# An audio-tower layer on eight cores: token projection of the first batch in split fp32r passes, a shorter warm-up, and batches 1 to 3 and the weight casts re-ordered

### Which function is being tuned?

```python
def tok(X, W, b):            # X: (32, 256, 256); row 0 of each batch is the readout
    readout, other = X[:, :1, :], X[:, 1:, :]
    W1, W2 = W[:256], W[256:]
    return gelu(other @ W1 + readout @ W2 + b)        # exact gelu
def attn(x):                 # 16 heads of 64, S = 255
    q, k, v = split_heads(x @ qkv_w.T)
    scores = q @ k.T * 64 ** -0.5 + emb_weight[rel_buckets(S)]
    return merge_heads(softmax(scores) @ v) @ o_w.T
def ffn(x):                  # integer weights, scaled by 1/127
    return (silu(x @ wg.T) * (x @ wu.T)) @ wd.T
h = tok(x)
h = h + attn(layernorm(h))
h = h + ffn(layernorm(h))    # float32 throughout
```

### What does the change do?

Batch 0's token projection becomes three fp32r passes for each block: its token block is split by GpSimd (high) and VectorE (low), the first token weight by ScalarE and VectorE. The readout rows are split too and kept as a high and a low row in one 128-row operand, so that the picking matmul of every batch is one fp32r matmul instead of one in fp32. The warm-up becomes 16 fp32r matmuls of 256 columns, and four more stand before and four behind batch 0's tokens. The bias matmul moves ahead of batch 0's tokens. Batches 1 to 3 stay in fp32; all of batch 3 now stands before the first queries and keys. The loads are ordered anew (all token blocks first, then three weight loads, then bias windows between the weights). Of the weight pieces six instead of ten are split before step 0; pieces 6 to 11 are split in steps 0 to 2, and the integer pieces' high halves in steps 3 to 8. The values of the second half of batch 0's first block are made one or two steps later.

```diff
--- before.py
+++ after.py
...
@@ -129,16 +130,22 @@
             w1 = sb("w1", [P, KD, D], F32, early)
             w2 = sb("w2", [P, KD, D], F32, early)
             hot_sb = sb("hot_sb", [BUCKETS, REL], F32, early)
-            r_sb = sb("r_sb", [B, D], F32, early)
             b_row = sb("b_row", [1, D], F32, early)
             rt = sb("rt", [P, KD, B], F32, early)
             emb_sb = sb("emb_sb", [BUCKETS, H], F32, early)
             ones_row = sb("ones_row", [1, P], F32, early)
-            warm = sb("warm", [P, P], F32, early)
+            warm = sb("warm", [P, D], F32R, early)
+            w1_hi = sb("w1_hi", [P, KD, D], F32R, early)
+            w1_lo = sb("w1_lo", [P, KD, D], F32R, early)
+            r_rows = sb("r_rows", [P, D], F32R, early)
+            pick = sb("pick", [P, B], F32R, early)
             ones_col = sb("ones_col", [P, 1], F32, early)
             table = sb("table", [1, 2], F32, early)
             lo_sums = sb("lo_sums", [P, 16], F32, early)
             lo_sum = sb("lo_sum", [1, 1], F32, early)
+            with ExitStack() as until_tokens:
+                x_hi = sb("x_hi", [P, TT, KD * P], F32R, until_tokens)
+                x_lo = sb("x_lo", [P, TT, KD * P], F32R, until_tokens)
             squares = sb("squares", [P, F], F32, early)
         hnT = sb("hnT", [P, 2, KD, T], F32R)
         gated = sb("gated", [P, GATED, T])
@@ -155,7 +162,7 @@
         V_GROUP = ((1, 0), (0, 0), (0, 1), (1, 1))
 
 
-        WARM_UP = 8
+        WARM_UP = 16
         LAST_PAIR = (B - 1, PAIRS - 1)
 
         GU_BANK = (7, 3, 7, 7, 3, 7)
@@ -198,13 +205,11 @@
             return sum(k <= n for k in POOL_PIECES)
 
 
-        HI_BEFORE_GELU, HI_BEFORE_STEPS = (6, 7, 8, 9), ()
-        HI_AT = {0: (10,), 1: (11, 12,), 2: (13,), 4: (14, 15,)}
-        LO_BEFORE_STEPS = (6, 7, 8, 9)
-        LO_AT = {0: (10,), 1: (11,), 4: (16, 17,), 5: (18,), 7: (19,), 8: (20,), 9: (21,)}
-        POOL_LO_AT = {2: (12,), 3: (13,), 6: (14,), 8: (15,)}
-        INT_HI_EARLY = (16, 17)
-        INT_HI_AT = {0: (18,), 1: (19,), 5: (20,), 7: (21,)}
+        HI_AT = {0: (6, 7, 8,), 1: (9, 10, 11,), 2: (12, 13,), 4: (14, 15,)}
+        LO_AT = {0: (6, 7,), 1: (8, 9, 10,), 2: (11,), 4: (16,), 5: (17,), 6: (18,), 7: (19,), 8: (20,),
+                 9: (21,)}
+        POOL_LO_AT = {2: (12,), 3: (13,), 5: (14,), 7: (15,)}
+        INT_HI_AT = {3: (16,), 4: (17,), 5: (18,), 6: (19,), 7: (20,), 8: (21,)}
 
         w1_in = sem("w1_in")
         hot_in = sem("hot_in")
...
@@ -328,27 +336,27 @@
                     sp.dma_start(out[batch, EVEN:S, :], rows[EVEN - P:S - P, 1, :]).then_inc(out_free, 16)
 
                 sp.dma_start(w2[:], tok_w[D:2 * D, :].rearrange("(k p) n -> p k n", p=P)).then_inc(r_in, 16)
-                load_x(0)
                 sp.dma_start(w1[:], tok_w[0:D, :].rearrange("(k p) n -> p k n", p=P)).then_inc(w1_in, 16)
-                load_weights(0)
-                load_x(1)
-                load_weights(1)
-                load_x(3)
-                load_x(2)
-                load_weights(4)
-                load_weights(2)
-                load_weights(3)
-                load_weights(5)
-                load_weights(7)
+                for batch in range(B):
+                    load_x(batch)
+                for j in range(3):
+                    load_weights(j)
                 sp.wait_ge(rel_stored, 16)
                 load_bias(0)
+                load_weights(3)
+                load_weights(4)
+                load_bias(1)
+                load_weights(5)
+                load_weights(6)
+                load_bias(2)
+                load_bias(3)
+                load_weights(7)
+                load_bias(4)
                 load_weights(8)
-                load_weights(6)
-                load_bias(1)
+                load_bias(5)
                 load_weights(9)
-                load_bias(2)
-                for g in range(3, PAIRS):
-                    load_bias(g)
+                load_bias(6)
+                load_bias(7)
                 for batch in range(B):
                     store(batch)
                 sp.wait_ge(out_free, 48 * B)
@@ -364,7 +372,14 @@
                                    base=0, pattern=[[-1, P]], channel_multiplier=1).then_inc(consts, 1)
                 pool.memset(minus_half[:], -0.5).then_inc(consts, 1)
                 pool.memset(prob[:], 0.0).then_inc(consts, 1)
-                pool.wait_ge(consts, 7)
+                pool.memset(r_rows[:].bitcast(F32), 0.0).then_inc(consts, 1)
+                pool.memset(pick[:].bitcast(F32), 0.0).then_inc(consts, 1)
+                pool.wait_ge(consts, 9)
+
+                def x_high():
+                    pool.wait_ge(x_in[0], 16)
+                    for t in range(TT):
+                        pool.tensor_copy(x_hi[:, t, :], xt[:, 0, t, :]).then_inc(x_split_hi, 1)
 
                 def piece_low(n):
                     loaded, hi, lo, _, _, _ = pieces[n]
@@ -413,10 +428,8 @@
                     pool.wait_ge(piece_in[j], 16)
                     pool.tensor_copy(hi, loaded).then_inc(int_hi, 1)
 
+                x_high()
                 layer_rstd(0, 0)
-                for n in INT_HI_EARLY:
-                    integer_high(n)
-
                 def step(G, i, g, prev, nxt):
                     if g == 4 and prev:
                         normalise(1, i - 1)
@@ -475,21 +488,35 @@
 
 
                 def tokens(batch, tiles=range(TT)):
-                    pe.wait_ge(x_in[batch], 16)
+                    if batch == 0:
+                        pe.wait_ge(w1_split_lo, 1)
                     for t in tiles:
                         dst = ps[:, tok_bank(batch, t), t * D:(t + 1) * D]
-                        for k in range(KD):
-                            pe.matmul(dst, xt[:, batch, t, k * P:(k + 1) * P], w1[:, k, :],
-                                      start=(k == 0), stop=False)
+                        if batch == 0:
+                            pe.wait_ge(x_split_lo, t + 1)
+                            split_mm(dst, lambda a, k: (x_hi, x_lo)[a][:, t, k * P:(k + 1) * P],
+                                     lambda b, k: (w1_hi, w1_lo)[b][:, k, :], range(KD), stop=False)
+                        else:
+                            pe.wait_ge(x_in[batch], 16)
+                            for k in range(KD):
+                                pe.matmul(dst, xt[:, batch, t, k * P:(k + 1) * P], w1[:, k, :],
+                                          start=(k == 0), stop=False)
                         if batch == 0 and t == 0:
-                            pe.wait_ge(r_out, 1)
-                        pe.matmul(dst, ident[0:B, batch:batch + 1].broadcast_to([B, P]), r_sb[:],
+                            pe.wait_ge(r_lo, 1)
+                            pe.wait_ge(picked, 2)
+                        pe.matmul(dst, pick[:, batch:batch + 1].broadcast_to([P, P]), r_rows[:],
                                   start=False, stop=True).then_inc(tok_mm, 1)
 
 
                 def keep_busy(n, bank=bank_qk):
                     for _ in range(n):
                         pe.matmul(ps[:, bank, 0:P], ident[:], ident[:], start=True, stop=True)
+
+
+                def keep_warm(n, width=D):
+                    for _ in range(n):
+                        pe.matmul(ps[:, bank_qk, 0:width], warm[:, 0:P], warm[:, 0:width],
+                                  start=True, stop=True)
 
 
                 def norm_transposed(n, batch):
...
@@ -633,8 +659,6 @@
                         if g == 2 and 2 <= i < B:
                             pe.wait_ge(biased, count(H, i, 2))
                             down(i - 2, has_lo)
-                        if G == 2:
-                            values(0, 3)
                         if g == 4 and 0 < i < B:
                             pe.wait_ge(biased, count(H, i, 6))
                             values(i, 3)
@@ -679,9 +703,12 @@
                             pe.wait_ge(gated_done, count(MT, i - 1, 4))
 
                     def late():
-                        if G == 1:
-                            pe.wait_ge(v_lo, count(4, 0, 0))
+                        if G == 2:
+                            pe.wait_ge(v_lo, count(4, 0, 1))
                             values(0, 2)
+                        if G == 3:
+                            pe.wait_ge(v_lo, count(4, 0, 2))
+                            values(0, 3)
                         if g == 2 and 0 < i < B:
                             pe.wait_ge(v_lo, count(4, i, 1))
                             values(i, 2)
@@ -755,22 +782,22 @@
                     down(B - 1, has_lo)
 
                 pe.wait_ge(warm_set, 1)
-                for _ in range(WARM_UP):
-                    pe.matmul(ps[:, bank_qk, 0:P], warm[:], warm[:], start=True, stop=True)
+                keep_warm(WARM_UP)
                 pe.wait_ge(r_in, 48)
-                pe.wait_ge(consts, 5)
+                pe.wait_ge(consts, 9)
                 readouts()
```

(90 more changed lines are left out.)

### What does the profiler show before the change?

The page is one execution under the profiler, slowest core; times in us unless marked ns, Lnnn a source line. Parts: engine busy times, 40 slices in busy tenths (PEclk is TensorE's granted clock), DMA queues, the critical chain, the costliest instruction groups (busy, mean ns, idle before and its releaser), DMA issues.

```text
span 271.4 us, 6160 instructions; the slowest of 8 cores (264.1 to 271.4 us)
## 1 busy us (share of the span) xinstructions
PE 251.4 (93%) x2258; PEld 221.9 (82%) x2258; DVE 207.6 (76%) x630; ACT 180.4 (66%) x497; POOL 152.8 (56%) x190
## 2 busy tenths in 40 slices
PE   8799998986789979999999999999999999888893
PEld 5445776976788879899999998999999999778793
DVE  0070467889978999988977999989778999877561
ACT  2132487777896887778876667788775778884060
POOL 3011212679677746996665469957546676573142
PEclk9655599999999999999999999999999999999999
DMA  5895999200000000000000000000001000000001
GB/s 132 230 308 166 247 249 271 82 0 0 2 0 4 1 4 2 0 2 1 2 0 2 17 26 4 0 2 0 2 0 42 1 4 2 0 4 0 20 21 43
DMA packets 8938, 12.85 MB, mean 47 GB/s; under 512 B 925, under 2 KB 6346, under 8 KB 8906
## 3 DMA queue, kind: packets, MB, share of 16 engines
q1 hardware_dynamic: 8504, 12.32, 16.4%
q10 hardware_dynamic: 402, 0.11, 0.3%
HBM read 11.34 MB, written 1.08 MB: 46 GB/s over the span
## 4 chain that ended last, share of the span: by engine, by line
PE 63%; DVE 15%; ACT 11%; issue 5%; DMA 2%; POOL 1%; SPq 0%; POOLq 0%; DVEq 0%; ACTq 0%
PE ps L464 35%; PE ps L563 7%; PE ps L534 7%; ACT prob L834 6%; PE ps L482 5%; PE ps L551 4%; DVE prob L1046 4%; PE ps L486 3%; DMA w<-tok_w 2%; DVE pT L1054 2%; DVE qk L1022 2%; PE ps L499 1%; ACT qk L820 1%; DVE heads L1082 1%; DVE heads L1084 1%
## 5 line engine op out<-in xcount | busy, mean ns | idle before, releaser
L394 POOL TENSOR_TENSOR prob<-prob,inv 128x510 f32<-128x510 f32 x63 | 64.3, 1039 | 48.1 <-DVE inv L1060 47.9
L834 ACT ACTIVATE prob<-prob,neg_top 128x255 f32<-128x255 f32 x128 | 63.5, 500 | 6.5 <-DVE neg_top L1046 6.4
L841 ACT ACTIVATE pT<-ps 128x512 fp32r<-128x512 f32 x64 | 34.8, 596 | 31.0 <-PE ps L551 31.0
L1046 DVE CUSTOM_DVE_ANT_0 prob<-ps,bias 128x255 f32<-128x255 f32 x128 | 47.3, 419 | 5.0 <-PE ps L534 4.1
L464 PE MATMUL ps<-xnT,wqk_hi 128*128 128x256 f32 x256 | 49.2, 291 | 0.6 <-DVE qk L1022 0.6
L563 PE MATMUL ps<-pT,v 128*128 128x256 f32 x256 | 39.1, 289 | 8.6 <-DVE pT L1054 8.4
L563 PEld LDWEIGHTS ps<-pT,v 128*128 128x128 f32 x256 | 33.8, 189 | 11.6 <-DVE pT L1054 10.2
L464 PEld LDWEIGHTS ps<-xnT,wqk_hi 128*128 128x128 f32 x256 | 40.2, 192 | 3.1 <-DVE qk L1022 1.0
L1054 DVE TENSOR_TENSOR pT<-ps,pT 128x512 fp32r<-128x512 f32 x64 | 41.6, 683 | 0.1
L464 PE MATMUL ps<-xnT,wqk_lo 128*128 128x256 f32 x128 | 36.3, 283 | 0.0
L534 PE MATMUL ps<-qk 64*128 64x256 f32 x384 | 31.4, 296 | 0.0
(11 more groups left out here) (106 smaller groups left out, 473.4 us busy)
## 6 DMA issues: line engine op xcount, KB each, us to landing
bias<-bias_rows SPq DMA_DIRECT2D x8, 384.0 KB, 12.2
wqk_raw<-w_qk SPq DMA_DIRECT2D x4, 512.0 KB, 11.1
xt<-x_cols SPq DMA_DIRECT2D x4, 256.0 KB, 9.4
wv_raw<-w_v SPq DMA_DIRECT2D x2, 512.0 KB, 12.4
wo_raw<-w_o SPq DMA_DIRECT2D x1, 1024.0 KB, 12.0
wg_raw<-w_gate SPq DMA_DIRECT2D x1, 768.0 KB, 14.2
wu_raw<-w_up SPq DMA_DIRECT2D x1, 768.0 KB, 8.0
wd_raw<-w_down SPq DMA_DIRECT2D x1, 768.0 KB, 15.1
```

The lines of the kernel that those rows point to most:

```text
L394: pool.tensor_tensor(pr, pr, by, ALU.mult).then_inc(prob_done, 1)
L834: ex = act.activation(pr, pr, ACT.Exp, bias=neg_top[:, g % 2, hh, t:t + 1], scale=-1.0, accum_out=total[:, g % 2, hh, t:t + 1])
L841: act.activation(transposed(0, half), transposed_in(half), ACT.Copy).then_inc(pT_hi, 1)
L1046: ins = dve.tensor_tensor_reduce(prob[:, g % 2, hh, t, 0:S], ps[:, bank_s[hh], t * T:t * T + S], falling(2 * g + hh, WINDOW - 1 - b0), 1.0 ...
```

### How long did it take before?

| what | before |
|---|---|
| time, median of 3 runs | 277.15 us (277.04 to 277.6) |
| profiled execution: span of the slowest core | 271.4 us (264.1 to 271.4 over the cores) |
| TensorE matmul busy | 251.4 us (93%) |
| VectorE busy | 207.6 us (76%) |
| ScalarE busy | 180.4 us (66%) |
| GpSimd busy | 152.8 us (56%) |
| mean granted TensorE clock, this core | 0.956 |
| data moved | 12.85 MB, mean 47 GB/s |

### Faster or slower?

Run time went down by 2.6%.

The changed kernel takes 270.2 us (269.64 to 270.62, 4 runs) where the kernel before took 277.1 us (277.03 to 277.6, 4 runs) on the same chip: ratio 0.9737, 95% interval 0.9707 to 0.9767, 6.9 us less.

What follows compares the result with a forecast made beforehand. TensorE at its low clock was taken to bound the opening. Step 0 about 7.5 us earlier, less 2.6 us for moved splits, gave net about 5 us: 272.0 us forecast, range 267.5 to 276.5.

Steps and rivals of the forecast that it cites:

- TensorE at the low clock limits the opening: In the opening TensorE was taken as the limit, busy without a gap at clock 0.50 while VectorE is nearly idle.
- the clock rises only after the dense fp32r stretch of the first queries: In the opening before the change, the clock rose only after that stretch; fp32 tokens behind it ran at full speed.
- batch 0's fp32r stretch raises the clock: Condition in the opening: batch 0's fp32r passes would bring TensorE to full clock, so six later fp32 tiles save 5.6 us.
- The work of the pick: Taking the fp32 readout-row pick out of eight token tiles saves 0.9 us each at the low clock, about 7 us.
- six fp32 tiles save a further 0.94 us each at the full clock: Token tiles after batch 0: if the clock rises, fp32 products drop from 2.00 to 1.06 us, about 5.6 us saved.
- batch 0's start slips by about 2 us: Batch 0's token passes wait for the splits, so they start about 2 us later, a cost in the opening.
- An idle of about 2.5 us before the first queries: First queries and keys wait behind batch 3's gelu and two piece splits, a cost of about 2.5 us.
- step 0 starts 7.5 us earlier: Sum of the opening's gains and costs: step 0 starts near 28 us instead of 35.8.
- the first bias window lands in time: The first bias window's load should arrive in time, with only three weight loads ahead of it; no cost counted.
- 2.6 us are given back by the splits moved into the steps: Four pieces move into steps where VectorE is busy 7.17 of 8 us; about 0.65 us each, 2.6 us lost.
- its net 5 us: Whole kernel: the earlier start of step 0 less what the moved splits give back, about 5 us gained.

### Why was the prediction right, and where its steps were not?

Forecast were 272.0 us (267.5 to 276.5) and a faster kernel; measured were 270.2 us against 277.1, ratio 0.9737. The direction and the leading idea, a TensorE that is held up at its low clock, were right; that the number came out so near is in part luck, as said at the end of this section.

The main cause of the gain is the form of the pick, the matmul that adds the readout's row to each token tile. Before, it read 4 of the 128 rows; now it reads 128, most of them zero. With the 4-row fp32 pick between the token tiles, TensorE comes up from its low clock late: after 17 to 24 us on seven of eight cores of the kernel before. With the 128-row pick the first low stretch of the changed kernel is over after 3 to 7 us on every core, in fp32r and in fp32. In numbers: the pick alone, put into the kernel before, gave 265.65 us against 275.3. The whole change with the 4-row fp32 pick took 284.7 us, with 37.5 us of low clock on the median core. The same with an fp32 pick over 128 rows took 270.5 to 271.6 us, with 8.5 us. So of the 14.5 us between 284.7 and 270.2 about 13 belong to the rows and 1 to 2 to the number type. Those 13 us hold two things: tiles that are shorter at any clock (1.30 us each instead of 1.70 at the full one, so about 3 us for eight, an estimate) and the clock, which has the rest.

That it is the clock that makes the time was shown apart: 20 matmuls without use, put into the kernel before, cut its low clock from 20.5 to 6.8 us and its time from 275.3 to 270.2 us. That run also shows that a 4-row pick doesn't pull the clock down: once it was up, it stayed up through the 4-row picks of the following tiles. Left open is why the rows matter for the rise: with 4 rows the weight loads also stand idle for 0.55 us ahead of each pick, as the load doesn't overlap the matmul before it, and no run took the one without the other.

The Trainium skill (TensorE: Matmul & The Clock Gate, Part 1) says that the throttled clock is the default and that activity releases it, by how busy the engine has been. The two levels agree with these traces, which grant 0.50 or 1.00 in the opening. Busy time as the profile counts it does not go with the clock here: in the changed kernel with 4-row picks, TensorE ran matmuls without a gap for 26 to 29 us at a clock of 0.50 on six cores, and with the new pick in the kernel before it was busy 1.17 of 4.00 us at 1.00, and fell to 0.50 only at 21.7 us, behind 4.4 us of idle.

Point by point:

- That TensorE at the low clock limits the opening: right. In the profiled execution of the kernel before, seven of eight cores stood at 0.50 for 17 to 24 us and needed 268 to 271 us; the one that did not needed 264.1 us.
- That the clock rises only after the dense fp32r stretch of the first queries: wrong as a rule. It held on the profiled core and two others (they rose at 32 to 33 us, the queries began at 29). On four cores the clock was back at 26.5 to 29.0 us, before their first queries. One core had been read.
- That batch 0's fp32r stretch raises the clock: the wrong agent. With batch 0's tokens back in fp32 the low stretches were as long (13.7 us on the median core) and the time 269.4 and 269.9 us. The forecast had the pick down as 0.9 us of work a tile; what it does to the clock was missed.
- The work of the pick, 0.94 us a tile at the low clock: right in size, 1.15 us became 0.21 (0.12 at the full clock), 7.0 us for the eight on the slowest cores, forecast were about 7. It left out that the fp32 product beside it gets shorter as well, 0.86 instead of 1.06 us at the full clock, as the weight loads overlap again.
- That six fp32 tiles save a further 0.94 us each at the full clock, 5.6 us in all: counted too high. On the core that the forecast read, the last two of them already ran at the full clock (products of 1.17 and 1.06 us). The six products save 4.5 us between the slowest cores (9.95 to 5.47 us), 4.0 of it in the first four.
- That batch 0's start slips by about 2 us: too small, it slipped by 4.0 (7.8 to 11.8 us, medians). The bias matmul, which waits for the one-hot load, and four warm matmuls stand ahead of it. With the old opening the median core was 3.2 us faster.
- An idle of about 2.5 us before the first queries: 2.7 measured, right. What was not foreseen is that the clock falls again behind it, for 3 to 10 us. With the first queries moved ahead of batch 3's tokens the kernel took 271.6 us, nothing gained: step 0's bias add then waited for the splits of the value weights.
- That step 0 starts 7.5 us earlier, near 28: 6.9 us, at 28.9.
- That the first bias window lands in time: right. The first bias add waited for the scores (0.8 us) and not for a load.
- That 2.6 us are given back by the splits moved into the steps: the slowest core does give back 2.6 us from the first bias add to that of batch 1 (54.4 to 57.0), the median core 0.9. But the moved splits are not the cause: put alone onto the kernel with the new pick they changed 265.65 us to 266.0. What goes with it is the low clock behind the idle: a core of the changed kernel that had 3.4 us of it needed 55.0 us from the one bias add to the other, one with 10.2 and 3.4 us needed 57.7. That step is read from the trace and was not tried alone.

Step 0's start came out because what was missed lies on opposite sides. Between the slowest cores of the two traces the picks save 7.0 us, batch 0's products 0.7, the other products 4.5, the transposes 0.6, the first queries 1.1 (the last two, at the full clock now, were not in the forecast), and the bias matmul, moved ahead, 1.8. Against this stand the start, 3.7 later, four warm matmuls (0.85), the idle before the first queries (2.7) and 1.5 of further waiting between them and the scores, not in the forecast either: 7.0 us net.

The time of 270.2 us near 272 is luck in part as well. The forecast took its net 5 us off the time of 277.1; the two profiled executions differ by only 3.6 us in their spans (271.4 and 267.8), while the times differ by 6.9. The kernel before's profiled execution was a mild one: slower executions have cores with a mean clock of 0.929, where its lowest is 0.952, so more was there to be gained.

### What carries over to other kernels?

Where TensorE is busy without a gap at a granted clock of 0.50, look at what stands between the large matmuls: here a small matmul over 4 rows in every tile kept the clock from rising for tens of microseconds, and padding it with zero rows to 128, in the same fp32, took the changed kernel from 284.7 to 271.3 us. Read the clock of all cores before a rule is made from one, since the time is that of the unluckiest. And try the parts of a change one by one: here one part was worth more than the whole, and the opening that was meant to warm the engine cost the median core 3.2 us once the pick was mended.

### What did the runs show of the hardware that was not expected?

- With 4-row picks in the stream of the changed kernel, matmuls without a gap for 26 to 29 us at a clock of 0.50 (the low clock itself lasted 34 to 41 us on those six cores); with the 128-row pick in the kernel before, a clock of 1.00 in a stretch with 1.17 of 4.00 us busy.
- After a burst of 20 fp32r matmuls the clock stayed at 1.00 through the same 4-row picks.
- The load side has no idle ahead of an fp32 pick over 128 rows, where it has 0.55 us at the low clock ahead of one over 4 rows; at the full clock the tiles follow each other every 1.30 instead of 1.70 us.
- The same program's cores differ by up to 20 us in time at the low clock in one execution: the kernel before had cores with 3.8 and with 23.9 us of it, and spans of 264.1 and 271.4 us.
